# A sparse-attention front split by sequence and run in one list with the expert combination and the sign-weight product, on one Trainium2 core

**Profile.** One profiled execution on the slowest core, in us unless ns is written; L12 is line 12 of the kernel. 1 busy time (PEld: TensorE's weight loads), 2 busy tenths in 40 slices (PEclk: granted clock), 3 DMA queues, 4 the chain that ended last, 5 costly groups with the idle time before them and its releaser, 6 DMA issues. The chain is left out here.

```text
span 1930.3 us, 29481 instructions
## 1 busy us (share of the span) xinstructions
PE 1682.2 (87%) x10866; PEld 1371.6 (71%) x10866; DVE 1476.8 (77%) x3059; ACT 1188.9 (62%) x2391; POOL 868.8 (45%) x854
## 2 busy tenths in 40 slices
PE   6899579978995567798879998889999999998899
PEld 4799247857993345696669787667777777776688
DVE  7888677667886677687778666788888888889666
ACT  4588246645881169416841543888888888888443
POOL 0775432105765500301531210267878878778411
PEclk9899779989997589798979998999999999999799
DMA  8797212315983200000010010000000100100111
GB/s 307 225 290 245 71 53 90 117 38 180 288 264 99 84 1 2 1 1 0 1 59 39 27 41 1 21 8 28 23 23 23 33 15 21 33 1 14 53 41 36
DMA packets 74605, 139.86 MB, mean 72 GB/s; under 512 B 11476, under 2 KB 52564, under 8 KB 73428
## 3 DMA queue, kind: packets, MB, share of 16 engines
q1 hardware_dynamic: 63700, 108.50, 17.2%
q0 software_dynamic: 10752, 29.37, 5.2%
HBM read 113.73 MB, written 24.12 MB: 71 GB/s over the span
## 5 line engine op out<-in xcount | busy, mean ns | idle before, releaser
L79 PE MATMUL ps<-H_r,wt_r 128*128 128x512 f32 (+1 forms) x732 | 287.1, 430 | 14.2 <-POOL wt_r L91 7.5
L91 DVE TENSOR_TENSOR work<-work,ps 128x512 f32<-128x512 f32 (+4 forms) x306 | 172.1, 562 | 108.3 <-ACT work L87 59.0
L79 PE MATMUL ps<-work_r 128*128 128x256 f32 (+2 forms) x1200 | 243.8, 294 | 6.5 <-DVE work_r L91 2.4
L87 ACT ACTIVATE work<-ps 128x512 f32<-128x512 f32 (+3 forms) x355 | 168.2, 496 | 127.3 <-PE ps L79 107.9
L79 PE MATMUL ps<-wt,work 128*128 128x256 f32 (+2 forms) x1144 | 224.8, 368 | 8.7 <-ACT work L87 5.9
L79 PEld LDWEIGHTS ps<-work_r 128*128 128x128 f32 (+1 forms) x1200 | 190.4, 188 | 20.8 <-DVE work_r L91 11.3
L79 PEld LDWEIGHTS ps<-wt,work 128*128 128x128 f32 (+1 forms) x1144 | 174.5, 199 | 37.9 <-ACT work L87 9.1
L79 PE MATMUL ps<-ering_r,work_r 128*128 128x256 f32 (+1 forms) x814 | 199.9, 314 | 0.4 <-ACT work L87 0.4
L99 DVE SCALAR_TENSOR_TENSOR wt<-ps,wt 128x511 f32<-128x511 f32 (+2 forms) x234 | 174.2, 747 | 22.9 <-ACT wt L87 17.2
L79 PEld LDWEIGHTS ps<-H_r,wt_r 128*128 128x128 f32 (+1 forms) x732 | 140.3, 192 | 71.3 <-issue 12.9
L87 ACT ACT_TABLE_LOAD x113 | 145.0, 1283 | 46.8 <-DVE lmv L119 28.3
(11 more groups left out here) (248 smaller groups left out, 4204.8 us busy)
## 6 DMA issues: line engine op xcount, KB each, us to landing
ering<-in_moe_w SPq DMA_DIRECT2D x87, 624.0 KB, 5.7
ye<-work SPq DMA_DIRECT2D x64, 256.0 KB, 5.1
wt<-in_ssd_wg SPq DMA_DIRECT2D x64, 128.0 KB, 2.2
ye<-early SPq DMA_DIRECT2D x1, 4096.0 KB, 14.5
wt<-in_ssd_wg SPq DMA_DIRECT2D x8, 512.0 KB, 3.6
Hd<-H SPq DMA_DIRECT2D x16, 128.0 KB, 1.7
wt<-in_ret_fc SPq DMA_DIRECT2D x2, 1024.0 KB, 12.2
work<-Hd,work POOLq DMA_INDIRECT x128, 4.2
```

The costliest lines, as they stand in the source:

```text
L79: self.last = self.e.matmul(o, l, r, start=start, stop=stop, skip_group_check=True)
L87: self.last = self.e.activation(o, a, f, **kw)
L91: self.last = self.e.tensor_tensor(o, a, b, op)
```

**Starting point.**

- Time, median of 3 runs: 1925.78 us
- Span of the profiled execution: 1930.3 us
- PE busy: 1682.2 us (87%)
- DVE busy: 1476.8 us (77%)
- ACT busy: 1188.9 us (62%)
- POOL busy: 868.8 us (45%)
- PE on the chain that ended last: 25% of the span

**Reference program.**

```python
# end of block 3 (top-6 experts of 32): six expert rows of every token, weighted and summed
y_tok = ye[flat_idx, safe_pos] * vmask
y = jnp.sum(y_tok.reshape(T, TOP_K, D) * topk_w[..., None], axis=1)

# block 4: product with the signs of the weights
alpha = jnp.mean(jnp.abs(w), axis=1, keepdims=True)
bw = jnp.where(w >= 0, 1.0, -1.0) * alpha          # (bw - w) + w
x = x + 0.5 * (layernorm(x) @ bw.T + bias)

# block 5: attention of 16 heads; keys and values outside a mask are zero
importance = (x @ Wi + bi)[..., 0]                 # x is layernorm(x); per sequence of 512
threshold = jnp.sort(importance)[:, ::-1][:, 102][:, None]
sparse_mask = importance > threshold               # or among the 32 highest
q = x @ Wq + bq
k, v = (x @ Wk + bk) * mask, (x @ Wv + bv) * mask
out = softmax(q k^T / 4) v                         # per head
x = x + out @ Wo + bo
```

**Change tried.** One list of steps, `mid_order`, takes the place of the lists of the first sign-weight stage and of the attention, and the barrier between the two goes. In it every round appends one addition of a gathered row, and beside it one step of each tile and of each sequence's front in progress. The front is split by sequence; that of a sequence begins when its four tiles are normed. Steps left over when the first front is done are appended between the steps of tiles 0 to 3 of the attention. Norm transposes are split into the transposes (`turning`) and the copy out (`turned`), the product into `mul` and `muls`. The bias of the product is a matrix product into the same bank instead of an addition on VectorE (in both sign-weight stages). GpSimd issues the gathers of tiles 2 and 3 ahead of its wait at the stage's border. The attention's transposed probabilities lie in buffers of their own, not in the ring of the gathers. Cut to its core:

```diff
--- before.py
+++ after.py
@@ -581,23 +581,74 @@
 
         def bin_order(si):
             todo, begun = [], set()
-            lazy = STAGES[si - 1] == "moe0"
 
             def tile(t):
-                if lazy:
-                    todo.append(("combine", si - 1, t))
-                    yield
-                    yield from tail_steps(todo, si, t, set())
-                    yield
                 todo.append(("mul", t))
                 yield
+                todo.append(("muls", t))
                 yield from after(todo, si, t, begun)
 
             pipeline([tile(t) for t in range(NT)], 9)
             return todo
 
-        def attn_order(si):
-            todo, live, begun = [], [], set()
+        def mid_order(si):
+
+            todo, begun, early, ready, heads = [], set(), Steps(), set(), []
+
+            def gathered():
+                for k in range(12, 6 * NT):
+                    todo.append(("add", si - 1, k // 6, k % 6))
+                    if k % 6 == 5:
+                        early.live.append(binned(k // 6))
+                    yield
+
+            def binned(t):
+                todo.append(("na", si, t))
+                yield
+                todo.append(("nb", si, t))
+                todo.append(("turning", si, t))
+                yield
+                todo.append(("turned", si, t))
+                todo.append(("mul", t))
+                yield
+                todo.append(("muls", t))
+                todo.append(("na", si + 1, t))
+                yield
+                todo.append(("nb", si + 1, t))
+                todo.append(("turning", si + 1, t))
+                yield
+                todo.append(("turned", si + 1, t))
+                ready.add(t)
+                if ready >= set(range(HALF * (t // HALF), HALF * (t // HALF) + HALF)):
+                    early.live.append(front(t // HALF))
+
+            def front(h):
+                todo.append(("imp", h))
+                yield
+                todo.append(("imps", h))
+                todo.append(("q", h))
+                yield
+                todo.append(("sign", h))
+                for j in range(4):
+                    todo.append(("equal", h, j))
+                    if j % 2:
+                        yield
+                todo.append(("qs", h))
+                todo.append(("rank", h))
+                yield
+                todo.append(("before", h))
+                todo.append(("pos", h))
+                yield
+                todo.append(("picks", h))
+                todo.append(("hs", h))
+                yield
+                todo.append(("hss", h))
+                todo.append(("keys", h))
+                yield
+                todo.append(("kT", h))
+                yield
+                todo.append(("values", h))
+                heads.append(h)
 
             def tile(t):
                 for step in ("scores", "scale", "PT", "av", "wo"):
@@ -605,14 +656,23 @@
                     yield
                 if t % 2 == 0:
                     yield
-                yield from after(todo, si, t, begun)
-
+                yield from after(todo, si + 1, t, begun)
+
+            early.live = [gathered(), binned(0), binned(1)]
+            while not heads:
+                early.step()
+            live = []
             for t in range(NT + 8):
+                if t == HALF:
+                    early.drain()
                 for age in (2, 0, 1, 3, 4, 5, 6, 7, 8, 9, 10):
                     if age == 0 and t < NT:
                         live.append(tile(t))
                     if 0 <= t - age < NT:
                         next(live[t - age], None)
+                    if t < HALF and age < 5:
+                        early.step()
+                        early.step()
             for g in live:
                 for _ in g:
                     pass
...
+        def pe_bin_weights(pe):
+            b = ps.take(pe, "bwT")
+            pe.wait_ge(V, "bw")
+            for c in range(2):
+                for o in range(2):
+                    pe.tr(b[:, c * 256 + o * 128:c * 256 + o * 128 + 128], M3.bw[:, o, cols(c)], ident)
+            pe.then_inc(PE, "bwT")
+
+        def pe_mul(pe, si, t):
+            b = ps.take(pe, "mul", si, t)
+            pe.mm(b[:, 0:256], bc(ident[:, 0:1], [128, 128]), wts["bin_b"], True, False)
+            need_hT(pe, si, [t])
+            pe.wait_ge(A, "bwT")
+            for c in range(2):
+                pe.mm(b[:, 0:256], hT[:, c, cols(t)], M3.bwT[:, c, :], False, c == 1)
+            pe.then_inc(PE, "mul", si, t)
+
...
+        def v_mul(v, si, t):
+            b = ps.of("mul", si, t)
+            v.wait_ge(PE, "mul", si, t)
+            v.stt(X[:, t, :], b.ap[:, 0:256], 0.5, X[:, t, :], ALU.mult, ALU.add).then_inc(V, "X", si, t).frees(b)
...
-        flat = [ering[:, j, i * 512:(i + 1) * 512] for j in range(5) for i in range(2)]
-        M4.P = [carve("wt", (4, 128)) for _ in range(10)] + [a.rearrange("p (m n) -> p m n", m=4) for a in flat[:2]]
-        M4.PT = [a.rearrange("p (m n) -> p m n", m=4) for a in flat[2:]]
+        M4.P = [carve("wt", (4, 128)) for _ in range(10)]
+        top["wt"] = mark + 7680
+        M4.P += [carve("wt", (4, 128)) for _ in range(2)]
+        M4.PT = [carve("wt", (4, 128)) for _ in range(5)] + [W(4, 128) for _ in range(3)]
+        M4.signs = W(512)
...
+        def pe_mid(pe, si):
             m_ = M4
+            pe_bin_weights(pe)
             for s in order[si]:
                 pe_step(pe, s)
-                t = s[-1]
-                if s[0] == "scores":
+                h = t = s[-1]
+                if s[0] == "mul":
+                    pe_mul(pe, si, t)
+                elif s[0] == "imp":
+                    b = ps.take(pe, "imp", h)
+                    need_hT(pe, si + 1, range(4 * h, 4 * h + 4))
+                    for c in range(2):
+                        pe.mm(b, bc(wi[:, c:c + 1], [128, 128]), hT[:, c, h * 512:h * 512 + 512], c == 0, c == 1)
+                    pe.then_inc(PE, "imp", h)
+                elif s[0] == "q":
+                    for m in range(4):
+                        b = ps.take(pe, "q", h, m)
+                        for c in range(2):
+                            pe.mm(b, wts["attn_wq"][:, c, cols(m)], hT[:, c, h * 512:h * 512 + 512], c == 0, c == 1)
+                        pe.then_inc(PE, "q", h, m)
+                elif s[0] == "pos":
+                    b = ps.take(pe, "pos", h)
+                    pe.wait_ge(V, "pre", h)
+                    pe.mm(b[:, 0:5], stri, m_.msk[:, h, :], True, False)
+                    pe.mm(b[:, 0:5], ones[:, :], m_.pre[:, h, :], False, True).then_inc(PE, "pos", h)
+                elif s[0] == "hs":
+                    b = ps.take(pe, "hs", h)
+                    for c in range(2):
+                        for j in range(4):
+                            pe.wait_ge(V, "oh", 4 * h + j)
+                            pe.mm(b[:, cols(c)], H[:, 4 * h + j, cols(c)], m_.oh[:, 4 * h + j, :], j == 0, j == 3)
+                    pe.then_inc(PE, "hs", h)
...
+        def a_mid(a, si):
             m_ = M4
+            a_bin_weights(a)
             for s in order[si]:
                 a_step(a, s)
-                t = s[-1]
-                if s[0] == "scores":
+                h = t = s[-1]
+                if s[0] == "sign":
+                    for j in range(4):
+                        a.wait_ge(V, "ncol", h)
+                        a.wait_ge(A)
+                        a.act(m_.signs, m_.imp[:, h, :], ACT.Sign,
+                              bias=m_.ncol[:, h, j:j + 1], accum_out=m_.sgn[:, h, j:j + 1]).then_inc(A, "sign", h)
+                elif s[0] == "qs":
+                    for m in range(4):
+                        b = ps.of("q", h, m)
+                        a.wait_ge(PE, "q", h, m)
+                        a.act(m_.qT[:, m, h * 512:h * 512 + 512], b.ap, ACT.Identity, bias=wts["attn_bq"][:, m:m + 1])
+                        a.then_inc(A, "q", h, m).frees(b)
+                elif s[0] == "hss":
+                    b = ps.of("hs", h)
+                    a.wait_ge(PE, "hs", h)
+                    a.act(m_.hs[:, :, cols(h)], b.ap[:, 0:256].rearrange("p (c n) -> p c n", c=2), ACT.Copy)
+                    a.then_inc(A, "hs", h).frees(b)
+                elif s[0] == "scores":
...
+        def v_mid(v, si):
             m_ = M4
             imp, junk, col = m_.imp, m_.junk, m_.col
+            v_bin_weights(v)
+            v.memset(m_.msk[:, :, 4:5], 0.0).then_inc(V)
+            v.memset(m_.pre[:, :, 0:1], 0.0).then_inc(V)
+            for s in order[si]:
+                v_step(v, s)
+                h = t = s[-1]
+                if s[0] == "muls":
+                    v_mul(v, si, t)
+                elif s[0] == "imps":
...
-                v.ts(m_.ncol[:, h, :], col[:, h, :], -1.0, ALU.mult).then_inc(V, "ncol", h)
+                elif s[0] == "equal":
+                    h, j = s[1:]
                     v.wait_ge(V)
...
```

(234 more changed lines are left out.)

49 lines of the change are left out of this document (6 added, 43 removed).

**Forecast.** VectorE was taken as the new limit from 609 to 785 us: 118 us of work at 80% gives 147 us for 176, 29 us gained, plus about 1 us in the sign product. Forecast 1896 us, range 1878 to 1912.

**After the run.** Change in run time: +0.54%.

The kernel became slower: 1938.75 us median (1937.97 to 1939.55, 4 runs) against 1926.18 us (1925.01 to 1929.13, 4 runs), ratio 1.0054, 95% interval 1.004 to 1.0068. Forecast were 1896 us, with a range of 1878 to 1912.

A forecast was written before the change was run, and what follows sets the result against it.

The forecast's parts named there:

- the second sequence's front hiding in the first tiles' attention: Second sequence's gathers, norms and front fall partly into the first tiles' attention; first four tiles some 55 us instead of 40.
- VectorE as the limit at 80%: From 609 to 785 us, VectorE's 118 us of work at an estimated 80% busy takes 147 us in place of 176.
- Independent work mixed in: From 609 to 785 us, mixing independent work raises VectorE's busy share from at most 70% before to 80%.
- The stages of the sum: Scores begin near 662 us, first four attention tiles take some 55 us, last four 40, ending near 757 us.
- gathers without a gap: GpSimd skips its 4.55 us idle at the border; 36 issues, 1.25 us apart, end near 651 us.
- The following sign product: The sign product behind the attention gains about 1 us.
- The strongest way to the other side: Mixed list makes four engines wait on each step, table loads at every norm; overlap eaten, about 1935 us; slower: chance 0.04.
- 29 us that were forecast from VectorE's idle time: From 609 to 785 us, overlapping the three stretches takes 147 us in place of 176, 29 us gained.

**Why the prediction was wrong.**

- **Main cause.** The change lost 0.54% because its list makes one addition of a gathered row per round. With three additions per round, and nothing else altered, the kernel was 0.49% faster than before, a swing of about 1%, 20 us. Each round also holds steps of the norms and of the front, which wait for another engine, and no engine passes by a step of its list that waits. So the additions came at the pace of the rounds, one every 2.26 us on average, with three per round one every 1.29. They free the gathers' buffers, and GpSimd, which can issue a gather every 1.25 us, stood idle 5.52 and 6.69 us at a time for them. The last addition ended 102.8 us after the first gather, in place of 67.7 before and 68.9 with three additions. Not all of these 35 us were lost: the second sequence, which needs those rows, reached its first scores 15.8 us later than before (163.8 after 148.0 us), and the attention ended 15.9 us later in the same two profiles. How much of the loss is the idle gathers, and how much that landed rows wait for their round (the last gather was issued at 665.62 us, its row was added after 685.65), the runs don't separate.
- **Second cause: the mix with the attention.** I counted on the second sequence's front hiding in the first tiles' attention. It did worse than not hiding: with all of the second sequence put ahead of the first scores, the kernel took 1932.6 us, 0.23% more than before where the change took 0.54% more, so the mix cost about 6 us. With three additions per round it cost 5.4 us (1920.6 us with it, 1915.22 without). Two places in the traces show how it can. In the kernel after, the last tile's square root waited 3.76 us behind exponentials and a table load, VectorE idled 4.08 us for it, and TensorE, idle since before, went on waiting for it. With three additions per round no norm was left in the mix; there TensorE was idle for 7.43 us until ScalarE, behind the exponentials of tile 0, copied out the second sequence's queries, in place of 1.10 us without the mix. That such places add up to the 6 us is argued and not shown. The Trainium skill, "Perfetto Trace Analysis", section "Tensor Engine Instruction (MATMUL, LD_WEIGHTS)", says that ScalarE, VectorE and GpSimd take their queued instructions strictly in order; the trace of the kernel after agrees, by the 3.76 us for which the square root had its input and did not start.
- **The step that failed: VectorE as the limit at 80%.** I divided VectorE's work of 118 us by an assumed share of 80% and got 147 us. Its share was 65% up to the end of the first front (40.34 of 62 us) and 51% from there to the third tile's scores (32.07 of 63). "Independent work mixed in" held for the work but not for its order: by the code the steps of one chain stand in adjacent rounds, and what lay between them did not cover the waits. A share of 84% was reached only with three additions per round, and only while gathers ran (39.41 of 47 us).
- **The stages of the sum.** The first scores were expected near 662 us and came at 671.3, which is 676.6 in the time of the profile before (there the first gather is issued 5.24 us later): a gain of 28 us where 43 were forecast. From the scores of tile 0 to those of tile 4 I gave 55 us in place of 40; it took 76.5, in place of 32.5. This is where the loss sits. The rest of the attention is unchanged (48.4 after 48.3 us); I had put 40 for it.
- **The second step that failed: gathers without a gap.** I expected 36 gathers 1.25 us apart, the last near 651 us, and put the wait for a free buffer at nothing. The gap at the border did go, and with three additions per round the last gather was issued 60.9 us after the first, in place of 64.5; with one addition it was 81.6.
- **What held.** The following sign product gained about 1 us: from the attention's last addition to its own last addition it took 25.3 us before (785.58 to 810.90), 24.0 after (796.21 to 820.16). The strongest way to the other side was named right, waits in one mixed list that eat the overlap, at about 1935 us; it got a chance of 0.04. That the measured 1938.75 us lies close to it is in part luck, as it reckoned with table loads at every norm, and there were four more. One reading was off without a part in the sum: of the 71.4 us of ScalarE in the attention before, exponentials are 46.2, and most of the rest is copies.
- **What the table loads cost.** There were four more, 5.1 us of ScalarE; two of them stand right ahead of the square root of a norm (678.08 and 700.42 us) and delayed it by 1.28 us each, so an estimate of their part in the loss is 2.6 us at most, if both norms lie on the path that ends last. With three additions per round the loads were five again, as before, and the mix still cost 5.4 us, so it does not need them. The Trainium skill, "ScalarE: Activation LUTs", section "What ACT_TABLE_LOAD costs", gives about 1283 ns for the load, as measured here, and about 1380 ns more for a drain; here the exponentials ended 0.01 us ahead of the load and the square root started 0.02 us after it, so at this place the load's own time is the whole cost.

Of the 29 us that were forecast from VectorE's idle time, about 15 can be had in this way: with three additions per round and all of the second sequence ahead of the first scores the kernel took 1915.22 us, 0.76% less than before. While gathers run the overlap works there, but the 40 us from 653 to the first scores at 693 us are still mostly one chain, with VectorE busy 25.8 us.

**What to carry to other kernels.**

When several chains are merged into one list that every engine follows in order, count rounds as well as work: an engine that waits at a step holds up all that stands behind it, and whatever is handed out one per round, here the freeing of transfer buffers, slows to the pace of the rounds (2.26 us here). Give the item that feeds another engine as many places per round as that engine can serve. Before mixing two chains, look whether one of them puts long blocks on an engine that the other needs for short steps.

**What the runs showed of the hardware that was not expected.**

A switch from exponential to square root cost its 1.28 us load and nothing more at the place looked at: exponentials end at 700.41 us, the load runs from 700.42, the square root starts at 701.72. And GpSimd's gathers keep about 1.25 us from one issue to the next (0.95 us of work, 0.30 idle) as long as buffers are free, whether the additions behind them come three at a time (1.29 us on average over the 36 gathers) or six (1.28).
